# Halo products as 48-row by 32-column pieces, and a convolution that takes strips in pairs

**Profile.** How to read it: one execution, slowest core, us unless ns; L and a number is a source line. 1 busy time by engine, 2 the same in 40 slices (tenths; PEclk the granted TensorE clock), 3 DMA queues, 4 the chain that set the end, 5 groups by cost and what they waited for, 6 DMA issues and landing times.

```text
span 9496.4 us, 427241 instructions
## 1 busy us (share of the span) xinstructions
PE 8253.4 (87%) x157090; PEld 5301.7 (56%) x157090; DVE 8209.8 (86%) x25336; ACT 5554.7 (58%) x13698; POOL 386.9 (4%) x1701
## 2 busy tenths in 40 slices
PE   2989889898898988979889798898989889798898
PEld 0474664746547465564655646556474564746547
DVE  6898888978889788897988989888898888988889
ACT  1384664846648365483755737557384664846648
POOL 2000000000000000000000000000000000000000
PEclk9999999999999999999999999999999999999999
DMA  5354453544435444454444544445454453544433
GB/s 154 106 139 122 113 134 104 143 121 117 129 105 143 120 116 129 107 141 120 118 126 109 136 117 126 127 112 134 111 134 125 112 134 105 143 122 113 130 97 93
DMA packets 743209, 1160.24 MB, mean 122 GB/s; under 512 B 108488, under 2 KB 250616, under 8 KB 742728
## 3 DMA queue, kind: packets, MB, share of 16 engines
q1 hardware_dynamic: 742856, 1155.14, 46.0%
HBM read 877.88 MB, written 276.82 MB: 122 GB/s over the span
## 4 chain that ended last, share of the span: by engine, by line
PE 48%; DVE 36%; issue 11%; DVEq 2%; DMA 2%; SPq 1%; ACT 1%; POOL 0%; ACTq 0%; POOLq 0%
PE tps L432 28%; PE tps L433 9%; DVE xparts L971 7%; DVE yp L783 6%; DVE xparts L973 5%; DVE acc L961 4%; DVE acc L966 3%; DVE acc L965 3%; PE pj L418 3%; DVE bst L761 2%; DVE acc L960 2%; DVE halo L788 1%; PE tps L508 1%; PE pf L486 1%; PE tps L515 1%
## 5 line engine op out<-in xcount | busy, mean ns | idle before, releaser
L432 PE MATMUL tps<-xs,wc 128*128 128x512 f32 x6144 | 2849.7, 599 | 36.5 <-POOL halo L353 36.4
L508 PE MATMUL tps<-wring,xparts 32*128 32x64 f32 x32768 | 1896.8, 295 | 862.9 <-DVE xparts L973 838.4
L508 PEld LDWEIGHTS tps<-wring,xparts 32*128 32x128 f32 x32768 | 1535.9, 188 | 1254.5 <-DVE xparts L973 892.5
L592 ACT ACTIVATE yp<-tps 128x256 f32<-128x256 f32 x1024 | 649.3, 634 | 2421.6 <-PE tps L433 2421.6
L432 PEld LDWEIGHTS tps<-xs,wc 128*128 128x128 f32 x6144 | 1143.7, 190 | 1613.0 <-issue 1612.2
L515 PE MATMUL tps<-wring,xparts 32*128 32x64 f16 x98304 | 1691.6, 190 | 27.9 <-issue 27.7
L515 PEld LDWEIGHTS tps<-wring,xparts 32*128 32x128 f16 x98304 | 1646.0, 104 | 31.4 <-issue 31.1
L663 ACT ACTIVATE tcols<-tps 128x1024 f32<-128x1024 f32 x1024 | 1034.6, 1010 | 111.0 <-PE tps L515 108.7
L621 ACT ACTIVATE xparts<-acc 128x512 f16<-128x512 f32 x1024 | 645.4, 630 | 716.8 <-DVE acc L961 716.8
L433 PE MATMUL tps<-halo,wh 96*128 96x512 f32 x2048 | 1049.2, 593 | 0.0
L859 DVE SCALAR_TENSOR_TENSOR x<-tps,sm,yp 128x256 f32 x1024 | 495.6, 484 | 592.9 <-ACT yp L592 454.1
(11 more groups left out here) (200 smaller groups left out, 11801.3 us busy)
## 6 DMA issues: line engine op xcount, KB each, us to landing
xs<-in_x SPq DMA_DIRECT2D x2048, 256.0 KB, 3.7
out<-halo SPq DMA_DIRECT2D x1024, 256.0 KB
halo<-in_x SPq DMA_DIRECT2D x3072, 64.0 KB, 2.6
wring<-wj_scratch SPq DMA_DIRECT2D x1024, 128.0 KB, 4.0
wj_scratch<-wring SPq DMA_DIRECT2D x64, 128.0 KB, 2.3
x<-in_d_all SPq DMA_DIRECT2D x1, 1152.0 KB
x<-in_e_main SPq DMA_DIRECT2D x1, 576.0 KB
tr<-in_trig SPq DMA_DIRECT2D x1, 256.0 KB
```

Source lines behind the costliest of these rows:

```text
L432: nc.tensor.matmul(cps[u], wc[:, t], xs[:, u // 2, u % 2, t:t + W], start=t == 0, stop=False)
L508: nc.tensor.matmul(tps[:, o:o + 4 * C], xn[rows, v, sg, p], wplain[rows, u], start=True, stop=False)
```

**Old kernel.**

| what | value |
|---|---|
| time, median of three | 9505.16 us |
| profiled execution, its own time | 9498.18 us |
| span of that execution in the trace | 9496.4 us |
| TensorE matmul busy | 8253.4 us (87%) |
| VectorE busy | 8209.8 us (86%) |
| ScalarE busy | 5554.7 us (58%) |
| GpSimd busy | 386.9 us (4%) |
| chain that ended last, largest lines | L432 28%, L433 9%, L971 7%, L783 6% |

**Task.**

```python
def reference(x, ...):                      # x: (16, 16, 512, 512) float32
    # layer 0: group norm, a routed mix of 3 expert kernels, 3x3 convolution, reflect padding
    h = _gn(x)
    routing = softmax(h.mean((2, 3)) @ fc_w.T + fc_b)
    kernels = einsum('bn,noihw->boihw', routing, w_experts)
    x = x + conv3x3_per_image(pad(h, 1, mode='reflect'), kernels) + bias
    # layer 1: group norm, rfft2, a complex 3x3 convolution over the spectrum, irfft2
    X = rfftn(_gn(x))
    x = x + irfftn(complex_conv3x3(X, w_real, w_imag) + b)
    return x
```

**Change tried.** The 96-row halo product of a strip, in which each of the two outer image rows touches only one of the 8 output rows, is replaced by two products of 48 rows by 32 columns. The upper outer row feeds output partitions 0 to 31, the lower one 96 to 127. `halo` holds, in partitions 0 to 47, the outer two rows of a pair of strips, and in 64 to 111 the two rows at the seam of the pair. The four pieces of a pair therefore lie on rows 0 or 64 and on columns 0 or 96 of the array. TensorE takes strips in pairs: first tap of both, four pieces, second and third taps of the one and then of the other; `sum_rows` comes between. SyncE loads the six halo transfers of a pair together, after a new semaphore `halo_done`, and ahead of the pair's two strip loads. GpSimd makes five edge copies a pair in place of three. The routing stage scales and uses the new shape of `wh`. The core of the diff:

```diff
-        ehalo = sb("ehalo", [96, NX, P])
+        ehalo = sb("ehalo", [P, NX, 64])
         wc = sb("wc", [P, 3, P])
-        wh = sb("wh", [96, P])
+        wh = sb("wh", [P, 64])
...
-        for t in range(3):
-            const_dmas.append((ehraw[2 * C * t:2 * C * (t + 1)],
-                               e_halo[2 * C * t:2 * C * (t + 1)].rearrange("(r c) x n -> c r x n", r=2)))
+        for half in (0, 64):
+            for t in range(3):
+                for r in range(2):
+                    const_dmas.append((ehraw[half + C * t:half + C * (t + 1), r], e_halo[C * (2 * t + r):C * (2 * t + r + 1)]))
...
                     for u in range(UN):
+                        i = it * UN + u
+                        if u % 2 == 0:
+                            if not first:
+                                sp.wait_ge(s["halo_done"], b * (NS // 2) + it * 2 + u // 2 - 1)
+                                settle(sp)
+                            inner = x[b, :, D * i + D - 1:D * i + D + 1] if isinstance(i, int) else x[b, :, bass.ds(D * i + D - 1, 2)]
+                            if first and u == 0:
+                                outer = x[b, :, 1:2 * D + 1:2 * D - 1]
+                            elif last and u == UN - 2:
+                                outer = x[b, :, W - 2 * D - 1:W - 1:2 * D - 1]
+                            else:
+                                outer = x[b, :, bass.ds(D * i - 1, 2, 2 * D + 1)]
+                            for half, rows in ((0, outer), (64, inner)):
+                                for t in range(3):
+                                    sp.dma_start(halo[half + C * t:half + C * (t + 1), u // 2, :, 3 - t:3 - t + W],
+                                                 rows).then_inc(halo_loaded[u // 2], 16)
                         if not first:
                             load_x(u)
-
-                        i = it * UN + u
-                        if first and u == 0:
-                            rows = x[b, :, 1:D + 1:D - 1]
-                        elif last and u == UN - 1:
-                            rows = x[b, :, W - D - 1:W - 1:D - 1]
-                        else:
-                            rows = x[b, :, bass.ds(D * i - 1, 2, D + 1)]
-                        for t in range(3):
-                            sp.dma_start(halo[32 * t:32 * t + 2 * C, u // 2, u % 2, 3 - t:3 - t + W],
-                                         rows).then_inc(halo_loaded[u // 2], 16)
...
-                    nc.gpsimd.tensor_copy(halo[0:32, v, :, 2:3], halo[0:32, v, :, 4:5]).then_inc(s["left_edges"], 1)
+                    nc.gpsimd.tensor_copy(halo[0:C, v, :, 2:3], halo[0:C, v, :, 4:5]).then_inc(s["left_edges"], 1)
                     pool.wait_ge(s["left_edges"], b * (NS // 2) + (g + 1))
                     settle(pool)
-                    nc.gpsimd.tensor_copy(halo[64:96, v, :, W + 1:W + 2],
-                                          halo[64:96, v, :, W - 1:W]).then_inc(s["edges_ready"], 1)
+                    nc.gpsimd.tensor_copy(halo[64:64 + C, v, :, 2:3], halo[64:64 + C, v, :, 4:5])
+                    nc.gpsimd.tensor_copy(halo[32:32 + C, v, :, W + 1:W + 2], halo[32:32 + C, v, :, W - 1:W])
+                    nc.gpsimd.tensor_copy(halo[96:96 + C, v, :, W + 1:W + 2],
+                                          halo[96:96 + C, v, :, W - 1:W]).then_inc(s["edges_ready"], 1)
...
-                for t in range(3):
+                for t in range(2):
                     nc.tensor.matmul(pstat[:, 8:9], wc[:, t], col(MU0), start=t == 0, stop=False)
-                nc.tensor.matmul(pstat[:, 8:9], wh[:], col(MUH, 96), start=False, stop=True).then_inc(s["g0_bps"], 1)
+                for r in range(2):
+                    nc.tensor.matmul(pstat[96 * r:96 * r + 32, 8:9], wh[0:48, 32 * r:32 * r + 32], col(MUH, 48), start=False,
+                                     stop=False)
+                nc.tensor.matmul(pstat[:, 8:9], wc[:, 2], col(MU0), start=False, stop=True).then_inc(s["g0_bps"], 1)
...
                 def conv_turn(it):
                     for u in range(UN):
                         k = b * NS + it * UN + u
-                        if u == 1 and it:
-                            sum_rows(it - 1, start=it == 1)
                         if u % 2 == 0:
                             pe.wait_ge(s["edges_ready"], b * (NS // 2) + it * 2 + u // 2 + 1)
                         pe.wait_ge(s["fold_done"], k + 1)
-                        for t in range(3):
-                            nc.tensor.matmul(cps[u], wc[:, t], xs[:, u // 2, u % 2, t:t + W], start=t == 0, stop=False)
-                        nc.tensor.matmul(cps[u], wh[:], halo[0:96, u // 2, u % 2, 2:2 + W],
-                                         start=False, stop=True).then_inc(s["conv_done"], 1)
+                        nc.tensor.matmul(cps[u], wc[:, 0], xs[:, u // 2, u % 2, 0:W], start=True, stop=False)
+                        if u % 2:
+                            for w in (u - 1, u):
+                                for r in range(2):
+                                    rows = slice(64 * ((w + r) % 2), 64 * ((w + r) % 2) + 48)
+                                    nc.tensor.matmul(cps[w][96 * r:96 * r + 32], wh[rows, 32 * r:32 * r + 32],
+                                                     halo[rows, w // 2, r, 2:2 + W], start=False, stop=False)
+                            for w in (u - 1, u):
+                                one = nc.tensor.matmul(cps[w], wc[:, 1], xs[:, w // 2, w % 2, 1:1 + W], start=False,
+                                                       stop=False)
+                                if w == u - 1:
+                                    one.then_inc(s["halo_done"], 1)
+                                nc.tensor.matmul(cps[w], wc[:, 2], xs[:, w // 2, w % 2, 2:2 + W], start=False,
+                                                 stop=True).then_inc(s["conv_done"], 1)
+                                if w == 0 and it:
+                                    sum_rows(it - 1, start=it == 1)
...
-            nc.vector.tensor_copy(ehalo[:].rearrange("k x (d o) -> k x d o", d=D),
-                                  ehraw.rearrange("k x (o d) -> k x d o", d=D))
+            nc.vector.memset(ehalo[:], 0.0).then_inc(s["ehalo_zeroed"], 1)
+            dve.wait_ge(s["ehalo_zeroed"], 1)
+            for half in (0, 64):
+                for r in range(2):
+                    rows = slice(half, half + 48)
+                    nc.vector.tensor_copy(ehalo[rows, :, 32 * r:32 * r + 32].rearrange("k x (d o) -> k x d o", d=2),
+                                          ehraw[rows, r].rearrange("k x (o d) -> k x d o", d=D)[:, :, 6 * r:6 * r + 2])
...
-            for t in range(3):
-                nc.vector.tensor_copy(ghm[:, 2 * C * t:2 * C * (t + 1)].rearrange("k (c r) -> k c r", r=2),
-                                      ghalo_raw[:, 2 * C * t:2 * C * (t + 1)].rearrange("k (r c) -> k c r", r=2))
+            for g in range(D):
+                nc.vector.tensor_copy(ghm[:, C * g:C * (g + 1)], ghalo_raw[:, 0:C])
```

More of the change, by code:

```diff
@@ L55 @@
 SEMS = """
-g1_nps g1_norm bias_added bterm_mm g1_fh g1_fl g1_fm waits_passed consts_loaded orders_built dall_packed bases_built wj_built
+ehalo_zeroed halo_done g1_nps g1_norm bias_added bterm_mm g1_fh g1_fl g1_fm waits_passed consts_loaded orders_built dall_packed bases_built wj_built
 left_edges edges_ready conv_done half_ready fold_done acc_zeroed rows_summed rows_kept sel4_built accc_done accs_done sq_done s_done sj_kept
@@ L100, in emit @@
         g1n = sb("g1n", [P, P])
-        ghm = sb("ghm", [P, 96])
+        ghm = sb("ghm", [P, P])
         idm = sb("idm", [P, P])
@@ L165, in emit @@
         emraw = spare(28, 3, NX * 3 * P).rearrange("k (x n) -> k x n", x=NX)
-        ehraw = spare(31, 1, NX * P)[0:96].rearrange("k (x n) -> k x n", x=NX)
+        ehraw = spare(31, 2, 2 * NX * P).rearrange("k (r x n) -> k r x n", r=2, x=NX)
         bdiag, brow = x1[0:32, 14, 0, 0], x1[0:32, 15]
@@ L395, in image @@
                 nc.tensor.matmul(pstat[:, 9:10], g1x[:], col(MV0), start=True, stop=True)
-                nc.tensor.matmul(pstat[0:96, 1:2], ghm[:], col(MV0), start=True, stop=True).then_inc(s["g0_mean"], 1)
+                nc.tensor.matmul(pstat[:, 1:2], ghm[:], col(MV0), start=True, stop=True).then_inc(s["g0_mean"], 1)
                 pe.wait_ge(s["g0_q"], b + 1)
                 nc.tensor.matmul(pstat[:, 2:3], g1m[:], col(Q0), start=True, stop=True)
-                nc.tensor.matmul(pstat[0:96, 3:4], ghm[:], col(Q0), start=True, stop=True).then_inc(s["g0_qps"], 1)
+                nc.tensor.matmul(pstat[:, 3:4], ghm[:], col(Q0), start=True, stop=True).then_inc(s["g0_qps"], 1)
                 pe.wait_ge(s["g0_pmb"], b + 1)
@@ L571, in image @@
                 nc.scalar.activation(col(SD0), col(VAR0), ACT.Sqrt)
-                nc.scalar.activation(col(SDH, 96), col(TMPB, 96), ACT.Sqrt).then_inc(s["g0_sd"], 1)
```

(15 more changed lines are left out.)

**After the run.** Change in run time: -2.2%.

The changed kernel takes 9289.01 us, the median of four runs (9283.89 to 9292.59), beside 9501.32 us for the kernel before on the same chip (9494.54 to 9506.56, four runs). The ratio is 0.9777, with a 95% interval of 0.976 to 0.9793: 212 us less, a gain of 2.2%.

A forecast was written before the change was run, and what follows sets the result against it. TensorE sets the convolution's pace: a turn of 14.94 - 3.44 + 2.36 = 13.86 us, taken as 14.1 for the loads. Saving 0.84 us in 256 turns, 215 us, less 25 at image ends, leaves 190: 9315 us, range 9215 to 9470.

The forecast's parts named there:

- The turn: Convolution on TensorE: a four-strip turn loses 3.44 us of full products, gains two 1.18 us groups, 14.94 to 13.86 us.
- a hint from the mixing stage: Mixing stage's four row groups: 98304 passes lasting 190 ns each take 1691.6 us, 17 ns apiece, suggesting row groups overlap.
- way to slower: Convolution: pieces sharing rows or columns run two at a time, group 2.05 us, turn 15.6, kernel about 9700; slower 0.16.
- The loads: Convolution: halo loads, strip loads, then edge copies take 13.6 to 14 us, so the turn is taken as 14.1 us.
- The end of an image: Convolution's end: two strips reach VectorE nearly together, losing 1.5 us an image, 25 us in all.
- VectorE as the next limit: Convolution: VectorE, after 1.77 us waiting for ScalarE's half each turn, needs about 13.2 us a turn, close to TensorE.

**Why the prediction was right.**

The prediction was 9315 us, 9215 to 9470; the kernel takes 9289 us, against 9501 before. The main cause is that the four 48-row by 32-column pieces of a pair of strips run at the same time on TensorE: they cost 1.18 us where two full halo products cost 1.71 us, and with full products put back into the otherwise unchanged new kernel it took 9560 us, so the pieces are worth 271 us. The rest of the rearrangement takes 56 us of that back.

- **The turn.** The sum said that a turn of four strips falls from 14.94 to 13.86 us, if a group of four pieces costs what the four products of `sum_rows` in their four column groups cost, 1.18 us. A turn now takes 13.88 us. That row groups would overlap as well as column groups rested on a hint from the mixing stage, and it held.
- **Whether all four overlap.** The prediction's way to slower was that pieces which share rows or columns run only two at a time, with a turn of 15.6 us and about 9700 us. That is the right price for another placement: with all pieces on the same rows the kernel took 9701.5 us, with all on the same columns 9697.8 us, and a turn 15.6 us. It did not happen because each piece of the change has its own corner of the array. The Trainium skill, page TensorEngine Tiling (Array Packing), section Tiling Modes, lists 64 by 32 among the tilings and says that different tiles work in parallel; the trace agrees, with eight passes in 0.99 us. The same page's Restrictions and Gotchas say that different row tiles cannot access one PSUM bank simultaneously. Here the two row groups write different partitions of each strip's bank, and four still run at once. Had each of the pair's two banks admitted one row group at a time, at most two pieces could have overlapped, at the 1.83 us measured for two at a time. The measurement decides.
- **The loads.** The prediction put the path from halo loads over strip loads to edge copies at 13.6 to 14 us, about one turn, and added 0.24 us to each turn for it, 61 us in all. In the middle of an image the path, from a pair's first tap to the end of the edge copies for the pair that takes its buffers, was 13.5 us (the median in the profile), with halo loads issued in 0.46 us each (2.76 us for six) and not the 0.63 of the sum, and the steady turn pays nothing, since the edges are mostly ready 0.2 to 0.7 us early. The cost sits at the start of each image, where SyncE works off halo loads before it can issue the strip loads (a wait of mostly 1.8 to 2.0 us before the third pair), and in single pairs later. About half of that wait is slow edge copies, one or two of the five, which took 0.5 to 0.75 us each there and not the 0.16 of the sum. With half of the halo loads left out the kernel took 9203 us, 86 us less. So the cost was real but lay elsewhere than the sum said. That its size came out near is luck: against that run the convolution stages of the changed kernel lose 74 us; those of the kernel before lost 24 us at their own starts (3831.7 us for 16 images, where the undisturbed ones take 238.0), so the change added 50 us, not 61.
- **The end of an image.** Two strips reach VectorE nearly together, for which 1.5 us an image was taken off. VectorE's last work of the stage now ends 5.57 us after TensorE's last pass in place of 4.16: 1.41 us, 23 us over 16 images.
- **VectorE as the next limit.** It was put at about 13.2 us a turn and was not reached: it is busy 12.36 us of 13.88, and a turn is still TensorE's without a break.

The forecast's saving of 190 us is 22 us below the 212 us measured. Between the two profiled executions, whose spans differ by 205.6 us, the convolution from first tap to last pass gave 221 us (the sum had 276 for the turns less 61 for the loads, 215) and the routing stage 9 us; the ends of the images took 23 us back. The mixing stage, which the change doesn't touch, came out 4 us shorter, and the start of the program, before the first image's statistics are ready, 5 us longer. The rest is within the spread of the runs.

**What to carry to other kernels.**

Products that use few rows and few columns of the array pay only when as many as possible run at once, and for that each needs rows and columns of its own: four pieces in four corners cost 1.18 us, two at a time about 2.0, and the two full products they replace 1.71. When a stage gets faster, follow the loads behind it through the issuing queue, at the start of the stage as well as in its steady state, since transfers put ahead of others make those begin later: here the strip loads came 1.5 us later at the start of an image than with half of the halo loads left out, and took as long to land (4.2 us against 4.3).

**What the runs showed of the hardware.**

- Row groups and column groups were equally good at letting float32 products overlap: two of either give 1.83 to 1.84 us for the same eight passes, and the products' moving data may differ between columns that share rows.
- Going to the small pieces and back costs about 0.3 us a group beyond the passes themselves (1.18 us where two passes in series take 0.86 us; 2.03 us where four take 1.72 us). The Trainium skill, page TensorEngine Tiling (Array Packing), section Tiling Modes, says that a change of tiling mode drains TensorE, which agrees with this.
- A wait of 1.99 us before the third pair of an image was followed by a stretch in which the granted clock was 0.82 on average, and four passes that usually take 1.88 us took 3.09. It was not so each time: the third pair waited 1.1 to 2.0 us in all 16 images, and the lower clock followed in four.
- GpSimd's edge copies usually took 0.18 us, but 45 of 2560 took over 0.4 us, 43 of them beside VectorE's multiply-and-add into `acc` (L893); the cause was not tested.
